# Scans over the ends of runs one slot later, spread values read behind the summing of scores, in the fused attention stages of a four-layer graph network

### What does this kernel compute?

```python
# layer 2 (one head, no gate)
scores = jnp.sum(Q[dst] * k_t, axis=-1) / scale * mu[edge_type]
seg_max = jnp.maximum(segment_max(scores, dst), -1e9)
exp_s = jnp.exp(scores - seg_max[dst])
attn = exp_s / (segment_sum(exp_s, dst)[dst] + 1e-10)
out = segment_sum(V[src] * attn[:, None], dst)
# layer 4 (eight heads, gated), then four more hops with the same weights
e = jnp.sum(fh[src] * ft[dst] * attn_p, axis=-1) / D * log_in[dst][:, None]
gate = jax.nn.sigmoid(gh[src] + gt[dst])
tag = jnp.exp(e - segment_max(e, dst)[dst]) * gate
a = tag / segment_sum(tag, dst)[dst]
f = (1 - ALPHA) * segment_sum(f[src] * a[..., None], dst) + ALPHA * feat0
```

### What was edited?

On VectorE the two scans over ends of runs for the maximum move from the end of slot 0 to slot 1, behind the row product; those for the sum move from the end of slot 2 to slot 3, behind the row product. The reads of the spread values (L851, L861) move from ahead of the sum of scores to behind it, to just ahead of their first use. On TensorE, `spread_runs` moves from ahead of the `want` matmuls to behind them. No instruction is added or taken away.

```diff
@@ TensorE, body of a turn @@
                 for k in range(RING):
-                    if k == 1 and is_chunk(c):
-                        spread_runs(c * 2 + 1, runs_max)
-                    if k == 3 and is_chunk(c):
-                        spread_runs(c * 2 + 2, runs_sum)
                     if is_group(g + 1):
...
                         ins.then_inc(wanted, 1)
+                    if k == 1 and is_chunk(c):
+                        spread_runs(c * 2 + 1, runs_max)
+                    if k == 3 and is_chunk(c):
+                        spread_runs(c * 2 + 2, runs_sum)
@@ VectorE, body of a turn @@
                         V.tensor_tensor(head_rows, head_rows, want[:, k % 2, :, 0:F], ALU.mult).then_inc(multiplied, 1)
+                    if here and k == 1:
+                        dve.wait_ge(ends_picked, c * 2 + 1)
+                        V.tensor_tensor_scan(runs_max[:, 1:TURN + 1], max_tiles[:, 0, :], ends[:, 1, :],
+                                             runs_max[:, 0:1], ALU.add, ALU.max)
+                        V.tensor_tensor_scan(runs_max[:, RUN - 1:RUN - 1 + TURN][:, ::-1], max_tiles[:, 1, :][:, ::-1],
+                                             ends[:, 0, :][:, ::-1], -BIG, ALU.add, ALU.max).then_inc(runs_made, 1)
+                    if here and k == 3:
+                        after_link()
+                        dve.wait_ge(ends_picked, c * 2 + 2)
+                        V.tensor_tensor_scan(runs_sum[:, 1:TURN + 1], sum_tiles[:, 0, :], ends[:, 1, :],
+                                             runs_sum[:, 0:1], ALU.mult, ALU.add)
+                        V.tensor_tensor_scan(runs_sum[:, RUN - 1:RUN - 1 + TURN][:, ::-1], sum_tiles[:, 1, :][:, ::-1],
+                                             ends[:, 0, :][:, ::-1], 0.0, ALU.mult, ALU.add).then_inc(runs_made, 1)
                     if gated and is_group(a):
                         dve.wait_ge(weights_copied, T - 1)
                         scale_rows(a, third, k)
...
-                    if here and k == 1:
-                        dve.wait_ge(runs_spread, c * 2 + 1)
-                        for side in range(2):
-                            ins = V.scalar_tensor_tensor(out=back_mine[:, side, :], in0=back[:, side, :], scalar=1.0,
-                                                         in1=of_tile[:, :], op0=ALU.mult, op1=ALU.mult,
-                                                         accum_out=carried[:, side:side + 1])
-                        linked(ins)
...
                     if here and k == 1:
+                        dve.wait_ge(runs_spread, c * 2 + 1)
+                        for side in range(2):
+                            ins = V.scalar_tensor_tensor(out=back_mine[:, side, :], in0=back[:, side, :], scalar=1.0,
+                                                         in1=of_tile[:, :], op0=ALU.mult, op1=ALU.mult,
+                                                         accum_out=carried[:, side:side + 1])
+                        linked(ins)
+                    if here and k == 1:
                         after_link()
                         linked(V.scalar_tensor_tensor(out=top[:, :], in0=max_flags[:, P + 1:2 * P + 1],
                                                       scalar=carried[:, 0:1], in1=top[:, :], op0=ALU.add, op1=ALU.max))
```

More of the change, by code:

```diff
@@ L857, in body @@
                         linked(V.tensor_copy(runs_max[:, 0:1], runs_max[:, TURN:TURN + 1]))
[L858 to L864, removed]
                     if is_group(g):
@@ L894, in body @@
                         linked(V.tensor_tensor_scan(total[:, :], sum_flags[:, 0:P], ex[:, :], 0.0, ALU.mult, ALU.add))
+                    if here and k == 3:
+                        dve.wait_ge(runs_spread, c * 2 + 2)
+                        for side in range(2):
+                            ins = V.scalar_tensor_tensor(out=back_mine[:, side, :], in0=back[:, side, :], scalar=1.0,
+                                                         in1=of_tile[:, :], op0=ALU.mult, op1=ALU.mult,
+                                                         accum_out=carried[:, side:side + 1])
+                        linked(ins)
                     if here and k == 3:
@@ L963, in body @@
                     add(b, k, 3)
[L964 to L969, removed]
                     if here and k == 2:
@@ L973, in body @@
                             linked(V.tensor_tensor(part, part, sum_tiles[:, 2, 0:1], ALU.mult))
[L974 to L979, removed]
                     if here and k == 3:
```

### Where does the old version spend its time?

How to read it: one execution, slowest core, us unless ns; L and a number is a source line. 1 busy time by engine, 2 the same in 40 slices (tenths; PEclk the granted TensorE clock), 3 DMA queues, 4 the chain that set the end, 5 groups by cost and what they waited for, 6 DMA issues and landing times. The chain is left out here.

```text
span 10630.0 us, 207432 instructions
## 1 busy us (share of the span) xinstructions
PE 5232.0 (49%) x24370; PEld 4414.0 (42%) x24370; DVE 5739.9 (54%) x17435; ACT 1955.9 (18%) x5224; POOL 7154.1 (67%) x7553
## 2 busy tenths in 40 slices
PE   1444444448677744443677744443444444444445
PEld 1333333335566633332566643333333333333333
DVE  7444544454677743334688864444444444444444
ACT  5000000003677720002566620000000000000002
POOL 6777677760777747772677747776777677767771
PEclk9999955559676755555777755555555555555556
DMA  1222222214666612221666632222222222222221
GB/s 44 56 56 56 56 55 56 56 52 198 183 177 176 177 50 56 56 56 48 166 178 175 177 93 56 56 56 59 56 56 56 59 56 56 56 59 56 56 56 38
DMA packets 819108, 889.13 MB, mean 84 GB/s; under 512 B 297386, under 2 KB 665304, under 8 KB 811450
## 3 DMA queue, kind: packets, MB, share of 16 engines
q0 software_dynamic: 259968, 590.81, 21.5%
q1 hardware_dynamic: 531324, 279.49, 9.5%
q10 hardware_dynamic: 26432, 6.82, 0.3%
HBM read 779.49 MB, written 117.36 MB: 84 GB/s over the span
## 5 line engine op out<-in xcount | busy, mean ns | idle before, releaser
L411 PE MATMUL sums<-onehot,rows 128*128 128x128 f32 x11256 | 2920.4, 440 | 4126.9 <-DVE rows L427 3224.4
L411 PEld LDWEIGHTS sums<-onehot,rows 128*128 128x128 f32 x11256 | 2509.5, 327 | 4538.5 <-DVE rows L427 2068.2
L387 POOL DMA_INDIRECT rows<-Ftab,idx x3216 | 3042.2, 946 | 1024.0 <-issue 948.9
L387 POOL DMA_INDIRECT rows<-Htab,idx x2412 | 2285.8, 948 | 834.9 <-issue 747.4
L506 DVE TENSOR_TENSOR acc<-acc,sums 128x128 f32 x5824 | 1669.5, 287 | 1161.2 <-PE sums L411 553.4
L427 DVE TENSOR_TENSOR rows<-rows,W 128x512 f32<-128x512 f32 x832 | 561.7, 675 | 1719.7 <-DMA rows<-Ftab,idx 1674.9
L654 POOL DMA_INDIRECT big<-Ktab,idx x832 | 790.9, 951 | 558.5 <-DMA idx<-kidx_groups 306.0
L654 POOL DMA_INDIRECT big<-FTtab,idx x832 | 815.4, 980 | 428.6 <-issue 230.2
L84 DVE TENSOR_TENSOR onehot<-iota_near,dloc 128x512 f32<-128x512 f32 x1456 | 993.8, 683 | 0.3
L427 DVE TENSOR_TENSOR rows<-rows,eweight 128x512 f32<-128x512 f32 (+1 forms) x416 | 280.8, 675 | 865.0 <-DMA rows<-Htab,idx 842.4
L705 PE MATMUL sums<-onehot,big 128*128 128x128 f32 x3328 | 682.5, 372 | 113.3 <-ACT big L762 85.9
(11 more groups left out here) (266 smaller groups left out, 5398.1 us busy)
## 6 DMA issues: line engine op xcount, KB each, us to landing
lone<-Ftab ACTq DMA_DIRECT2D x7552, 0.5 KB
lone<-Ftab SPq DMA_DIRECT2D x6784, 0.5 KB
lone<-Htab ACTq DMA_DIRECT2D x5664, 0.5 KB
lone<-Htab SPq DMA_DIRECT2D x5088, 0.5 KB
win<-Dtab SPq DMA_DIRECT2D x832, 68.0 KB
win<-Qtab SPq DMA_DIRECT2D x832, 64.0 KB
rows<-Ftab,idx POOLq DMA_INDIRECT x3216
Ktab<-kv SPq DMA_DIRECT2D x49, 1024.0 KB
```

The costliest lines, as they stand in the source:

```text
L387: nc.gpsimd.indirect_dma_start(rows[:, k, u, :], None, table, bass.IndirectOffsetOnAxis(ap=idx[:, n % 2, k, u:u + 1], axis=0)).then_inc(fe ...
L411: ins = nc.tensor.matmul(sums[:, k % BANKS, u, :], lhsT=lhsT, rhs=onehot[:, k, u, :], start=True, stop=True)
```

### How fast was the old version?

| what | value |
| --- | --- |
| time, median of 3 | 10625.56 us |
| profiled execution, time / span | 10632.08 us / 10630.0 us |
| busy over the span: PE, DVE, ACT, POOL | 49%, 54%, 18%, 67% |
| ungated fused stage, 2800 to 3700 us: busy PE / DVE / ACT / POOL | 662.39 / 664.51 / 648.87 / 668.31 us |
| its granted TensorE clock, DMA share | 0.71, 0.67 |
| gated fused stage, 5150 to 6050 us: busy PE / DVE / ACT / POOL | 665.01 / 758.02 / 576.35 / 676.12 us |
| its granted TensorE clock, DMA share | 0.75, 0.68 |
| row product L842, all 416 | 278.3 us, 669 ns each |
| sum of scores L870, all 416 | 280.4 us, 674 ns each |
| gated stage only, between product and sum: scaling L809, gate add L867 | 0.67 us, 0.17 us |
| a group of 8 `want` matmuls L690, full clock / half clock | 1.15 us / 2.07 us |

### What was predicted before the run?

The prediction took VectorE's serial chain through TensorE to bound the fused stages, with GpSimd's gathers hardly slower a bound. +31 us ungated and +16 us gated made +47 us, less some 7 us: 10665 us, range 10600 to 10750 us.

### Did it help?

Slower: a run takes 1.9% more time than it did.

| | before | after |
| --- | --- | --- |
| time, median (lowest to highest) | 10625.4 us (10622.51 to 10632.63) | 10823.57 us (10821.08 to 10829.58) |
| ratio, 95% interval | | 1.0186 [1.0169, 1.0204] |
| profiled execution, time / span | 10632.08 / 10630.0 us | 10829.58 / 10827.6 us |

What follows compares the result with a forecast made beforehand.

Steps and rivals of the forecast that it cites:

- The direction: Whole kernel: slower by over 0.2%, chance 0.57; within 0.2%, chance 0.25.
- Its milder case: Ungated fused stage, after the maximum scan: L884 starts about 0.8 us later where `want` takes 1.15 us at full clock.
- the row product ahead of the scan: VectorE: the 0.65 us product moves into the wait, but the scan starts no sooner where TensorE sets it.
- the gated stage: Gated fused stage: scaling and gate add between scan and reads cover most of `want`; +0.3 us per turn, +16 us.
- losses of the ungated stage: Ungated fused stage: spread and reads come later behind `want`; net +0.6 us per turn, +31 us.
- The give-back: Second pair of scans: VectorE arrives later and no longer waits there, so part comes back; waits of 1.5 us each.
- The 7 us: Fused stages: some 7 us taken off the sum where gathers would have held VectorE anyway.
- The other side: Both fused stages: product fills waits, `want` in time, about 45 us idle goes, 10585 us; faster by over 0.2%: 0.18.

### Why was the prediction wrong?

**The main cause.** The change makes the kernel slower because TensorE's small matmul that spreads the scanned ends back to the rows now stands behind the four tiles of `want` matmuls, and VectorE needs its result sooner than they are done. With TensorE's order alone put back the kernel took 10614.64 us against 10823.57 with the change and 10624.95 before (18 runs, where the first four gave 10625.4); with TensorE's part alone moved it took 10905.94 us. The two engines keep their own lists and meet at semaphores (the Trainium skill, "Trainium Architecture — The Big Picture", section "Inside one NeuronCore"; the trace agrees: the scans were done at 3220.4 and their spread ran at 3222.67, just behind `want`).

**What held.** The direction, and the way it comes about. For slot 1 of the ungated stage the prediction took scan to update from 1.6 to 3.3 us at the half clock; the sampled turn shows 3.22 us and the mean rose from 1.61 to 3.16 us. Its milder case, 0.8 us with `want` at the full clock, did not occur in that slot: `want` took 2.07 us in all 50 turns read of either kernel. That the row product ahead of the scan would gain little was also right: VectorE's half of the change by itself gave 0.9991 [0.9982, 1.0001].

**The first term that was mis-sized: the gated stage.** The prediction put +0.3 us per turn there, since scaling and gate add "cover most of `want`". Measured: 21.00 to 23.18 us, +2.18 us per turn, seven times as much. Over 50 turns of the stage `want` starts 1.27 us after the scan on average, held by ScalarE's copy that ends at 1.13 us, and lasts 1.95 us; the spread starts at 3.14 us and the reads at 3.80 us, while VectorE is done with its scores at 1.59 us. So the cover comes too early: the scaling and the gate add are already spent by 1.59 us, and 2.2 us of idling follow. The product (0.65 us) now stands ahead of the scan instead of behind it, so the two stretches on either side of the scan are taken together: from `at_ends` to the update it was 3.15 us before and 5.50 us after, 2.35 us more; the other stretches together give about 0.2 us back. The duration of `want` also moved, from 1.72 to 1.95 us, as it ran mostly at the half clock (1.2 GHz) in 40 of 50 turns instead of 27, but those 0.23 us are only about a tenth of the loss.

**The second: losses of the ungated stage that were put at nothing.** The prediction took +0.6 us net per turn, 1.7 us less what slot 3 would give back, so about 1.1 us. Measured: 20.55 to 22.25 us, +1.70 us. The give-back held: 1.04 us, in the two stretches up to the scan of the sum. But the prediction gave the second spread, which now stands behind `want` too, no cost: from scan to update of the sum it took 0.48 us more. And it gave none to slot 0, where VectorE waits for ScalarE's copy of the scores (28.6 instead of 4.8 us in 900): 0.51 us more. Another 0.2 us lies in small shares over the other stretches. With the spread of slot 1 put ahead again and slot 3 alone behind `want`, the ungated turn was 21.78 us against 20.15 with both ahead, so slot 3's spread is dear by itself, and 0.4 us of that is again in slot 0. Slot 1 on top of it added only 0.47 us there, so the two losses do not add up.

**The sum.** (1.70 + 2.18) us over 52 turns is 202 us, against 198 measured; the forecast terms made 47 us. The 7 us that the prediction took off, for turns in which gathers would have held VectorE anyway, have no figure in these runs; in the ungated stage GpSimd moved away from its limit: with 0.30 us behind each, its gathers filled 809.5 of 900 us (615.4 + 647 x 0.30) after the change, against 879.4 us before (668.5 + 703 x 0.30).

**The other side** of the prediction (the product fills VectorE's waits, GpSimd's surplus idle of some 45 us goes, and the time is 10585 us; 10625.56 less 45 would be 10581) failed on its condition that `want` is over in time. Even where that condition is met, with TensorE's order as before, the time was 10614.64 us: GpSimd is full at 16 gathers a turn of about 1.25 us each (0.95 us and 0.30 us of gap), 20.0 us, and the ungated turn was 20.15 us.

**Clock or place.** By these figures the lower granted clock is the smaller part of the gated loss. With slot 1's spread ahead of `want` and slot 3's behind it, `want` of slot 1 lasted 1.88 us, nearly the 1.95 us of the change, and the turn took 20.98 us, as before the change (21.00). As an estimate from these figures, even `want` at the full clock in every turn (1.19 us instead of 1.95) would leave about 1.4 of the 2.18 us. What stays open is the exact share, as the mean clock of the stage moved with the order too (0.78 with that spread ahead, 0.69 with both behind), and why the first part of the turn (slot 0) waits longer for the scores: the runs show that it does, not by which path.

### What carries over to other kernels?

When a small result on one engine feeds a serial chain on another, its place in the producer's list must be counted with everything ahead of it, and that from the time at which the work ahead can start (here the copy by a third engine), not only with its duration. An estimate that counts what is given back later in a turn must also price every other place where a result now comes late: here the give-back was sized well, and the second spread and slot 0 were left out. Work counts as cover for a wait only if it is still to be done when the wait begins. Two halves of a reordering are worth separate runs: here one cost 281 us by itself, and the other was worth 82 us only to soften it.

### What did the runs show of the hardware?

The granted clock of TensorE changed with an order alone: 0.69 in 5200 to 6000 us with both spreads behind `want`, 0.76 with both ahead, and 0.78 with only that of slot 3 behind, with the same matmuls. So it fell when slot 1's spread went behind too, and with that came VectorE's long waits in this stage (67.7 us for the spread of slot 1). With the lower clock a matmul is dearer: 3164 recorded in these 800 us took 592.85 us (187 ns each), where with both spreads ahead 3574 took 588.10 us (165 ns each). So a matmul's place can come back as dearer work on TensorE, and this was not in the forecast. That it does so through the waits on the other engine is likely but not shown, and which idle stretch of TensorE lowers the clock was not tried.
